# A gated delta rule block on one core: the prologue's order of work written out slot by slot, with the gates and the first inverse in front

**Profile.** One profiled execution on the slowest core, in us unless ns is written; L12 is line 12 of the kernel. 1 busy time (PEld: TensorE's weight loads), 2 busy tenths in 40 slices (PEclk: granted clock), 3 DMA queues, 4 the chain that ended last, 5 costly groups with the idle time before them and its releaser, 6 DMA issues. The chain is left out here.

```text
span 1284.0 us, 27478 instructions
## 1 busy us (share of the span) xinstructions
PE 1170.7 (91%) x9678; PEld 819.6 (64%) x9742; DVE 976.3 (76%) x2605; ACT 920.9 (72%) x2371; POOL 369.4 (29%) x283
## 2 busy tenths in 40 slices
PE   6765899999999999999999999999999998888888
PEld 4343576666666666666666666667666666666666
DVE  4686689857995789768985799578976898687544
ACT  3766977888878877897788887887788776543321
POOL 0001333323333223333233333322333223433200
PEclk9878999999999999999999999999999999999999
DMA  4023110131004200401014100420040101500000
GB/s 149 25 49 71 31 42 10 36 83 38 9 9 93 58 9 6 91 27 42 10 26 92 38 9 9 93 54 12 7 83 19 34 22 52 128 1 2 9 9 18
DMA packets 131112, 51.60 MB, mean 40 GB/s; under 512 B 103296, under 2 KB 123584, under 8 KB 130976
## 3 DMA queue, kind: packets, MB, share of 16 engines
q1 hardware_dynamic: 130976, 49.83, 17.0%
HBM read 35.99 MB, written 13.83 MB: 39 GB/s over the span
## 5 line engine op out<-in xcount | busy, mean ns | idle before, releaser
L925 POOL TENSOR_TENSOR rho<-msq,half 128x4 f32<-128x4 f32 x64 | 65.3, 1020 | 728.8 <-DVE msq L1164 728.8
L1065 DVE SCALAR_TENSOR_TENSOR acc<-raw,cw,acc 128x1024 f32<-128x1024 f32 x192 | 261.1, 1360 | 6.8 <-ACT acc L770 4.6
L519 PE MATMUL l<-hT,wp 128*128 128x512 f32 x472 | 226.5, 603 | 15.3 <-ACT acc L770 9.2
L519 PEld LDWEIGHTS l<-hT,wp 128*128 128x128 f32 x472 | 85.8, 193 | 81.2 <-issue 73.2
L670 PE MATMUL p<-wo,ogT 128*128 128x256 f32 x512 | 127.4, 392 | 0.0
L593 PE MATMUL gb_ps<-wz,hT 128*128 128x512 f32 x256 | 127.0, 618 | 0.0
L921 POOL TENSOR_TENSOR qe<-kq,qe 128x512 f32<-128x512 f32 x64 | 110.9, 1733 | 21.2 <-ACT qe L826 21.2
L914 POOL TENSOR_TENSOR xm<-xc,cst 128x512 f32<-128x512 f32 x64 | 81.6, 1274 | 97.8 <-DMA xc<-x_scratch 92.1
L914 POOL TENSOR_TENSOR xt<-xtc,cst 128x512 f32<-128x512 f32 x64 | 104.2, 1628 | 1.6 <-DMA xtc<-xt_scratch 1.5
L788 ACT ACTIVATE v<-tr,kabs 128x128 f32<-128x128 f32 x240 | 68.6, 369 | 49.7 <-PE tr L530 49.5
L1116 DVE TENSOR_TENSOR prod<-blk,xu 128x126 f32<-128x126 f32 (+35 forms) x488 | 99.9, 246 | 5.5 <-DMA blk<-nt_scratch 4.4
(11 more groups left out here) (234 smaller groups left out, 2525.5 us busy)
## 6 DMA issues: line engine op xcount, KB each, us to landing
wp<-wqkvT SPq DMA_DIRECT2D x64, 128.0 KB, 2.2
wz<-wzT SPq DMA_DIRECT2D x8, 512.0 KB, 4.6
nt_scratch<-xtu SPq DMA_DIRECT2D x8, 512.0 KB, 5.0
blk<-nt_scratch SPq DMA_DIRECT2D x8, 512.0 KB, 3.3
wo<-woutT SPq DMA_DIRECT2D x8, 512.0 KB, 3.5
x_scratch<-xu SPq DMA_DIRECT2D x8, 384.0 KB, 4.9
xt_scratch<-xtu SPq DMA_DIRECT2D x8, 384.0 KB, 5.4
xc<-x_scratch SPq DMA_DIRECT2D x8, 384.0 KB, 4.6
```

The costliest lines, as they stand in the source:

```text
L519: m = pe.matmul(proj_bank(a, hf)[:, :], wp[:, kt, t, :], hT[:, kt, hf * 512:hf * 512 + 512], start=(kt == 0), stop=(kt == KT - 1))
L1065: dve.scalar_tensor_tensor(out=acc[:, a % 2, :], in0=raw[:, a % 2, k:k + S], scalar=cw[:, col, k:k + 1], in1=acc[:, a % 2, :], op0=ALU.mul ...
```

**Old kernel.**

- time, median of 3 runs: 1286.13 us (1283.55 to 1288.13)
- the profiled execution: time, span: 1285.77 us, 1284.0 us
- busy over the span: TensorE, VectorE, ScalarE, GpSimd: 91%, 76%, 72%, 29%
- TensorE busy and granted clock, 30 to 135 us: 70.5 of 105 us, 0.73 to 1.00
- TensorE busy and granted clock, 180 to 200 us: 19.60 of 20 us, 1.00
- VectorE, 180 to 200 us; 220 to 250 us: 18.77 of 20 us; 28.83 of 30 us

**Task.**

```python
# x: 1024 tokens x 256, float32; HK = 16 key heads, HV = 32 value heads, DK = DV = 128
mod = (silu(c) @ wmod).reshape(1, 6, 1, 256)
sa, ca, ga, sb, cb, gb = (mod[:, i] for i in range(6))
ga = (2 * (ga >= 0) - 1) * maximum(abs(ga), 0.25)          # gb likewise
h = layernorm(x) * (1 + ca) + sa
x = x + ga * attn(h)
h = layernorm(x) * (1 + cb) + sb
x = x + gb * ffn(h)                                        # ternary weights, sigmoid(x1) * x2

def attn(h):
    z = h @ W_z.T; beta = sigmoid(h @ W_b.T)
    g = -exp(A_log) * softplus(h @ W_a.T + dt_bias)
    q, k, v = split(silu(causal_conv(h @ W_qkv.T, conv_w)))     # 4 taps for each channel
    q, k = l2norm(repeat(q, 2)), l2norm(repeat(k, 2))
    g = cumsum(g) inside a chunk;  decay[i, j] = exp(g_i - g_j) for j <= i, else 0
    M = strictly_lower((k * beta) @ k.T * decay)
    Ainv = solve_triangular(eye + M, eye, lower=True)
    v_t, k_cum = Ainv @ (v * beta), Ainv @ (k * beta * exp(g))
    for each chunk:
        v_new = v_t - k_cum @ state
        out = q * exp(g) @ state + lower(q @ k.T * decay) @ v_new
        state = state * exp(g_last) + (k * exp(g_last - g)).T @ v_new
    return (norm_weight * rmsnorm(out) * silu(z)) @ W_out.T
```

**Modification.** The ten filling slots s = -11 to -2 no longer follow SLOT: FILL_STEPS writes out, for each of them, the order of steps that every engine takes. Gate logits and decay come ahead of the first tile's taps. The copies of the cumulated gates out of PSUM and the first of the three bf16 pieces move from VectorE to ScalarE, and the two exponentials of the gates go behind the logarithm of the first group. Of the taps only those of tile 5 stand between pieces of the first inverse; those of tiles 6, 7 and 8 stand behind it (the order before had parts of tiles 4 to 7 between pieces, and four taps directly behind). The copies of the modulation move to ScalarE, and VectorE's six operations on the output gates (gab, nwh) move from before slot 0 to the head of slot 7, with other scratch memory. The first projection waits for two of the four pieces of hT instead of all.

```diff
--- before.py
+++ after.py
@@ -48,18 +48,36 @@
 
 INV_CUTS = (0, 4, 7, 10, 12, 14, 16, 18, 21, 24, 27, 31)
 INV_AT = {2: {"va": 0, "vc": 1}, 3: {"va": 2, "vc": 3}, 4: {"va": 4, "vb": 5, "vc": 6}, 5: {"va": 7, "vb": 8, "vc": 9}, 6: {"va": 10}}
-INV_FIRST = {2: {"va": 0, "vb": 1, "vc": 2}, 3: {"va": 3, "vb": 4, "vc": 5}, 4: {"va": 6, "vb": 7, "vc": 8}, 5: {"va": 9, "vb": 10}}
 GROUP_AT = {0: ("dk", "dm", "ln", "ab", "dg"), 1: ("dexp", "ntd"), 3: ("qn",), 6: ("xt",)}
 
 SLOT = ["J.expand", "C.ks", "J.gate", "F.a", "A.p0", "A.dk", "C.og", "F.x", "A.t0", "C.y", "A.dexp", "J.mask", "F.ha", "J.kq", "F.b", "C.ot", "C.o",
         "J.nt", "A.v0", "A.t1", "C.su", "F.hb", "A.tr0", "J.y4", "A.ntd", "A.dm", "J.z", "F.c", "A.va", "J.x4", "A.xt", "A.ln", "A.ab",
         "F.q", "C.yo", "A.vb", "J.y5", "F.d", "A.tr1", "A.t2", "A.qn", "A.p1", "J.x5", "A.silu", "A.dg", "A.vc", "C.rho", "C.fw"]
+FILL_STEPS = (
+    "p0.0 logits p1.0 decay p0.1 p1.1 t0.0 t1.0 t2.0",
+    "gates t0.1 t1.1 t2.1 silu.0 silu.1 split p0.2 p1.2 tr0.0 tr1.0 taken dk tr0.1 tr1.1 p0.3",
+    "dm ln t0.2 t1.2 ab p1.3 dg t2.2",
+    "dexp ntd silu.2 p0.4 p1.4 t0.3 t1.3 t2.3 silu.3 tr0.2 tr1.2 gneg",
+    "t0.4 t1.4 t2.4 p0.5 p1.5 silu.4 tr0.3 tr1.3 modulation inv.0 inv.1 inv.2",
+    "p0.6 p1.6 tr0.4 tr1.4 t0.5 t1.5 t2.5 silu.5 inv.3 inv.4 qn inv.5",
+    "p0.7 p1.7 tr0.5 tr1.5 inv.6 inv.7",
+    "inv.8 inv.9 inv.10",
+    "xt t0.6 t1.6 t2.6 silu.6 p0.8 p1.8 tr0.6 tr1.6",
+    "t0.7 t1.7 t2.7 silu.7 p0.9 p1.9 tr0.7 tr1.7 t0.8 t1.8 t2.8 silu.8",
+)
 FFN0 = G * NC - NC
 
 
 def steps(s):
 
 
+    if s < -1:
+        for step in FILL_STEPS[s + FILL].split():
+            name, _, i = step.partition(".")
+            yield name, (1, int(i or 0)) if name in ("inv", "dk", "dm", "ln", "ab", "dg", "dexp", "ntd", "qn", "xt") else CT + int(i or 0)
+        return
+    if s == NC - 1:
+        yield "signs", 0
     c = s % NC
     n = s // NC + 2
     for step in SLOT:
@@ -79,7 +97,7 @@
             if 0 <= x < SLOTS:
                 yield name, x + CT
         elif 1 <= n <= G:
-            pieces = (INV_FIRST if n == 1 else INV_AT).get(c, {})
+            pieces = INV_AT.get(c, {})
             if name in pieces:
                 yield "inv", (n, pieces[name])
             elif name in GROUP_AT.get(c, ()):
@@ -407,6 +425,7 @@
                 m.then_inc(s_pro["mod"], 1)
 
             def gate_logits():
+                pe.wait_ge(s_pro["hT"], 4)
                 pe.wait_ge(s_in, 16 * 5)
                 for c in range(NC):
                     for kt in range(KT):
@@ -432,6 +451,8 @@
                 for c in range(NC):
                     m = pe.matmul((p0, o_ps)[c // 4][0:HV, (c % 4) * C:(c % 4 + 1) * C], g0[:, c, :], tri, start=True, stop=True)
                 m.then_inc(s_pro["gcs"], 1)
+
+            def gates_taken():
                 pe.wait_ge(s_pro["mask"], 4)
                 pe.wait_ge(s_pro["gcs_sb"], 2)
                 pe.wait_ge(s_pro["split"], 2)
@@ -506,7 +527,7 @@
             pe.wait_ge(s_pro["csil"], 1)
             mod_cols(range(0, 4))
             turn()
-            pe.wait_ge(s_pro["hT"], 4)
+            pe.wait_ge(s_pro["hT"], 2)
 
             def tile_step(name, a):
                 n, par, t, col = place(a)
@@ -514,6 +535,8 @@
                 if name[0] == "p":
                     if hf == 0:
                         pe.wait_ge(s_w[t], 16 * n)
+                    elif a == CT:
+                        pe.wait_ge(s_pro["hT"], 4)
                     pe.wait_ge(proj_taken, 2 * a + hf - (a <= 2 * CT + 1))
                     for kt in range(KT):
                         m = pe.matmul(proj_bank(a, hf)[:, :], wp[:, kt, t, :], hT[:, kt, hf * 512:hf * 512 + 512], start=(kt == 0), stop=(kt == KT - 1))
@@ -682,12 +705,14 @@
                         chunk_step(name, i)
                     elif name in ("a", "b", "c", "d"):
                         ffn(i, name)
-                if s == -FILL:
-                    gate_logits()
-                if s == 2 - FILL:
-                    gates()
-                if s == -6:
-                    modulation()
+                    elif name == "logits":
+                        gate_logits()
+                    elif name == "gates":
+                        gates()
+                    elif name == "taken":
+                        gates_taken()
+                    elif name == "modulation":
+                        modulation()
 
             up(2, 5)
             for t in range(HT):
@@ -735,6 +760,19 @@
 
             def gates():
                 act.wait_ge(s_pro["gcs"], 1)
+                act.activation(gcs_sb, kq_ps[:, 0:NC * HV].rearrange("p (c h) -> p c h", c=NC), ACT.Copy).then_inc(s_pro["gcs_sb"], 1)
+                act.activation(glob[:, 1, :, :], kq_ps[:, NC * HV:2 * NC * HV].rearrange("p (c h) -> p c h", c=NC), ACT.Copy).then_inc(s_pro["gcs_sb"], 1)
+                act.wait_ge(s_pro["gcs"], 2)
+                for i, b in enumerate((p0, o_ps)):
+                    m = act.activation(pieces[0][:, i * 512:(i + 1) * 512], b[0:HV, :], ACT.Copy)
+                m.then_inc(s_pro["split"], 1)
+
+            def modulation():
+                act.wait_ge(s_pro["mod"], 3)
+                act.activation(gab[:, :, :], p0[:, :].rearrange("p (a n) -> p a n", a=2), ACT.Copy).then_inc(s_pro["gate"], 1)
+                act.activation(modc[:, 6:10], gb_ps[:, 6:10], ACT.Copy).then_inc(s_pro["modc0"], 1)
+
+            def gate_factors():
                 act.wait_ge(s_pro["gcs_sb"], 2)
                 act.activation(glob[:, 2, :, :], gcs_sb, ACT.Exp).then_inc(s_pro["gl"], 1)
                 act.activation(glob[:, 3, :, :], glob[:, 1, :, :], ACT.Exp).then_inc(s_pro["gl"], 1)
@@ -874,10 +912,14 @@
                         chunk_step(name, i)
                     elif name in ("ha", "hb", "c", "d"):
                         ffn(i, name)
-                if s == -FILL:
-                    gate_logits()
-                if s == 2 - FILL:
-                    gates()
+                    elif name == "logits":
+                        gate_logits()
+                    elif name == "gates":
+                        gates()
+                    elif name == "modulation":
+                        modulation()
+                    if name == "ln" and i[0] == 1:
+                        gate_factors()
 
             tanh(2, 5)
             evac_pair(3)
@@ -1009,18 +1051,7 @@
                                          op0=ALU.mult, op1=ALU.mult).then_inc(s_pro["g"], 1)
                 dve.scalar_tensor_tensor(out=lnb, in0=ba[:, :, 0:HV], scalar=0.0, in1=sp_l[:, :, 0:HV], op0=ALU.min, op1=ALU.subtract).then_inc(s_pro["lnb"], 1)
 
-            def gates():
-                dve.wait_ge(s_pro["gcs"], 1)
-                dve.tensor_copy(gcs_sb, kq_ps[:, 0:NC * HV].rearrange("p (c h) -> p c h", c=NC)).then_inc(s_pro["gcs_sb"], 1)
-                dve.tensor_copy(glob[:, 1, :, :], kq_ps[:, NC * HV:2 * NC * HV].rearrange("p (c h) -> p c h", c=NC)).then_inc(s_pro["gcs_sb"], 1)
-                dve.wait_ge(s_pro["gcs_sb"], 1)
-                dve.wait_ge(s_pro["lnb"], 1)
-                dve.tensor_tensor(glob[:, 0, :, :], lnb, gcs_sb, ALU.subtract).then_inc(s_pro["glob"], 1)
-
-                dve.wait_ge(s_pro["gcs"], 2)
-                for i, b in enumerate((p0, o_ps)):
-                    m = dve.tensor_copy(pieces[0][:, i * 512:(i + 1) * 512], b[0:HV, :])
-                m.then_inc(s_pro["split"], 1)
+            def gates_split():
                 dve.wait_ge(s_pro["split"], 1)
                 for i, b in enumerate((p0, o_ps)):
                     m = dve.tensor_tensor(low[0:HV, i * 512:(i + 1) * 512], b[0:HV, :], pieces[0][:, i * 512:(i + 1) * 512], ALU.subtract)
@@ -1029,7 +1060,12 @@
                 dve.tensor_copy(pieces[1], low[0:HV, :]).then_inc(s_pro["split"], 1)
                 dve.wait_ge(s_pro["split"], 3)
                 dve.tensor_tensor(pieces[2], low[0:HV, :], pieces[1], ALU.subtract).then_inc(s_pro["split"], 1)
-
+                dve.wait_ge(s_pro["gcs_sb"], 2)
+                dve.wait_ge(s_pro["lnb"], 1)
+                dve.tensor_tensor(glob[:, 0, :, :], lnb, gcs_sb, ALU.subtract).then_inc(s_pro["glob"], 1)
+                dve.wait_ge(s_pro["glob"], 1)
+
+            def gate_signs():
                 dve.wait_ge(s_pro["gl"], 1)
                 dve.tensor_scalar(glob[:, 2, :, :], glob[:, 2, :, :], -1.0, None, ALU.mult).then_inc(s_pro["glob"], 1)
                 dve.wait_ge(s_pro["gl"], 2)
@@ -1037,13 +1073,12 @@
                 dve.wait_ge(s_pro["zero"], 5)
 
             def modulation():
-                dve.wait_ge(s_pro["mod"], 3)
-                dve.tensor_copy(gab[:, :, :], p0[:, :].rearrange("p (a n) -> p a n", a=2)).then_inc(s_pro["gate"], 1)
-                dve.tensor_copy(modc[:, 6:10], gb_ps[:, 6:10]).then_inc(s_pro["modc0"], 1)
                 dve.wait_ge(s_pro["modc0"], 2)
```

(27 more changed lines are left out.)

**Predicted.** The prediction took the chain to the first inverse, and VectorE inside it, to bound the prologue. The inverse ending 15 us earlier, less 6 us given back behind it, made 9 us net: 1277 us, range 1270 to 1282.5 us.

**After the run.** Run time went down by 0.7%.

The changed kernel took 1274.85 us (median of 6 runs, 1273.36 to 1279.22) against 1284.24 us before in the same comparison (6 runs, 1281.63 to 1288.13): ratio 0.993, 95% interval 0.9906 to 0.9955. A second comparison gave 1272.74 against 1286.52 us, ratio 0.9887 (0.9855 to 0.9918). So the change saves 9 to 14 us. The profiled execution took 1274.39 us with a span of 1272.6 us, 11.4 us shorter than before.

A forecast was written before the change was run, and what follows sets the result against it.

The forecast's parts named there:

- The chain bounds the prologue: First 118 us: VectorE and the chain to the first inverse set the time, and savings there shift everything behind.
- The start of the inverse: Before the first inverse: its start moves from 74.2 to 70 us.
- the last product of VectorE ahead of the trip through DRAM to the inverse: In the prologue: it ends at 56 instead of 65.0 us, with blk 9.2 us later.
- The wait for ScalarE's modulation copy ahead of the inverse: VectorE waits while ScalarE copies two tiles and squares two query tiles first, so the inverse starts at 70 us.
- Fewer taps between the pieces of the inverse: Inside the first inverse: with only tile 5's three taps (3.9 us) left, the stretch is 23.6 instead of 34.5 us.
- gave 5 to 6 back behind the inverse: Between inverse and first slot's gate exponential: ScalarE takes about 15 instead of 9.6 us, 5 to 6 us more.
- the sum 15 - 6 = 9 us: Whole prologue: inverse ends 15 us earlier, 6 us are given back behind it, net gain 9 us.
- The output gates: They leave the first inverse and return 3 us of VectorE work to slot 7, expected mostly hidden there.
- The way to the slower side: First slots: late VectorE and ScalarE, blocked queue starts inverse beyond 78 us, about 1291 us; slower by over 0.3%: 0.04.

**Why the prediction was right on the time and wrong on where it comes from.**

**The main cause.** The kernel became 9 to 14 us faster because the chain of steps ahead of the first inverse (VectorE's elimination on the 32x32 blocks) became shorter, and most of the gain is gone when the work that was taken off VectorE at the head of that chain is put back. With the whole change in place except that the copies of the cumulated gates and of their first bf16 piece (2.1 us) went back to VectorE, the kernel took 1280.7 instead of 1272.7 us: 8.0 of the 13.8 us that it was below the kernel before. Part of these 8 us goes with TensorE's granted clock, as told below. With the modulation copies and output gates put back as well it took 1281.85 us. What is left, 4.7 us, is the new order alone. The fewer taps (VectorE's convolution steps) between the pieces of the inverse gave nothing.

**The chain bounds the prologue: right.** The prediction said that VectorE and the chain to the first inverse set the time while TensorE has room, and that what is saved there shifts all that follows. The first chunk's product nt came 12.5 us earlier, and products at 260, 399 and 661 us came 12.6 us earlier as well. The span became 11.4 us shorter.

**The start of the inverse: right in kind, half its size.** Predicted was a start at 70 us instead of 74.2; it was 65.2. The term that was mis-sized is the last product of VectorE ahead of the trip through DRAM to the inverse, forecast to end at 56 us; it started at 50.77 and took 1.23, so it ended at 52.0 us. The wait for ScalarE's modulation copy ahead of the inverse was forecast, and it was there (5.06 us). With VectorE's one operation that needs this copy moved behind the inverse, the wait was 0.40 us and the kernel took 1270.3 us, a gain that is likely but inside the noise. What the prediction had not counted is how a delay of VectorE grows on this chain: with the 2.1 us of gate copies put back that product came 5.9 us later, by the copies, by 1.7 us of waiting for TensorE's sums, and by 2.3 us more of waiting behind a projection that TensorE ran at the lower clock.

**Fewer taps between the pieces of the inverse: right as a duration, wrong as a gain.** The stretch was forecast at 23.6 instead of 34.5 us and measured 24.1 (65.20 to 89.28). The prediction took these 11 us in and gave 5 to 6 back behind the inverse; it was 7 there (16.5 instead of 9.6 us until the gate exponential). The runs show that the placement itself is worth next to nothing. Late taps alone, in the kernel before, ended the inverse 7.9 us earlier and brought the first nt 0.9 us forward, ratio 0.9983 (0.9962 to 1.0004). The whole change with the taps spread again took 1273.8 us and had its first nt 1.6 us earlier than with the late taps. A tap that leaves the inverse has to run behind it, and there ScalarE, which had stood idle for 9.0 us, works off three tiles in a row. So the sum 15 - 6 = 9 us, which is 12.5 us at the mark for which it was made (the first chunk's gate exponential, at 105.81 instead of 118.33 us), has two errors in it that cancel in part: too much credit for the taps, too little for the chain in front. That 9 us stands so near the 9.4 us of the first comparison is partly luck; the second measured 13.8.

**The output gates: right.** Together with the modulation copies they took 3.2 us of VectorE between the pieces of the first inverse. In slot 7, where the five operations on the output gates now stand (239.28 to 241.7 us), they delayed no later product. Their own worth is small: putting them and the modulation copies back on top of the gate copies moved the time from 1280.70 to 1281.85 us, a difference inside the noise of two comparisons.

**The early gate logits: their size is not shown.** With the first slot's order and the wait for hT undone, VectorE began 3.1 us later, the first nt came 1.7 us later, and the kernel took 1276.7 us. The start of VectorE varies by as much between executions that share the new first slot, so neither the 3.1 nor the 1.7 us is a safe price.

**The way to the slower side did not come.** It was a queue that blocks the inverse's start beyond 78 us. It started at 65.2 us, and the longest wait of VectorE between its first gate operation and the inverse was 5.1 us.

**The clock: part of the gain, of a size that stays open.** In the kernel before, TensorE was idle for 3.3 us around 52 us, and then ran its next projection in 3.62 us with a granted clock of 0.50 in 55 to 60 us (1.2 of 2.4 GHz). In the changed kernel the granted clock was 1.00 from 30 to 60 us (2.4 GHz) and such a projection took 1.88 us. With the moved work back and ten unused products in TensorE's gaps, the stretch of 45 to 60 us went from 0.78 to 1.00 and the first nt came 1.2 us earlier, counted from VectorE's start. That is likely too little: the unused products were themselves 1.3 us in the way of the transposes behind them, and the whole kernel took 1277.2 instead of 1281.85 us. Read from the rows, the clock can be more. With only the gate copies put back, the second chunk's nt was 7.5 us late, and of these 0.6, 2.3 and 1.8 us, 4.7 in all, stand behind products at the lower clock. The first of those products (3.49 instead of 1.98 us) ran ahead of the first copy, so that the copies cannot have caused it. The ten executions of that kernel took from 1276.3 us, at a mean granted clock of 0.988, to 1286.2 us, at 0.980; in the thirteen of the kernel before beside it, time and clock did not go together. So the 8 us are the copies and the clock together, and no run separates them.

In the kernel before, the slow projection stood behind a gap of 3.3 us. The Trainium skill ("TensorE: Matmul & The Clock Gate", section "Why this matters for your kernels") says to avoid idle gaps of TensorE between bursts of products, because the clock falls back to half. This case agrees in that each projection of 3.5 or 3.6 us stood behind gaps, ahead of the inverse of 1.1 to 3.3 us; but a gap alone does not decide it, since behind the same gap of 2.05 us a projection took 1.98 us in the changed kernel and 3.49 with the gate copies back.

**What stays open.** How the 4.7 us of the order alone divide among its steps was not measured, apart from the first slot. The size of the whole gain is 9.4 us in one comparison and 13.8 in the other. VectorE's first gate operation stood anywhere from 22.7 to 25.8 us in seven profiled executions that share the new first slot: TensorE's first product started between 9.8 and 12.1 us, and its first projection took 1.88 to 2.92 us. That spread can be part of the difference.

**What to carry to other kernels.**

In a chain over three engines, look for small work of the busiest engine at the head of the chain and give it to one that is waiting there; here a kernel with 2.1 us of copies put back took 8 us longer, some of it by TensorE's lower clock. Moving work from in front of a milestone to behind it does not count as a gain until something that was idle behind it takes it up: add up the stretch to the next point that every order must reach, here the first nt, and not to the milestone. When such a chain has gaps on TensorE, read the granted clock with the durations, since the next product can take twice its time, and compare several executions before a single profile is taken for the price of a step.

**What the runs showed that was not expected.**

**Taps that slow down beside GpSimd.** The ten taps behind the inverse of the changed kernel took 14.82 us, 1.48 each, where a tap alone takes 1.28. On the second profile of the changed kernel the taps that started at 94.3 and 96.7 us took up to 2.37 and 2.17 us. GpSimd expanded the first blocks at that time:

```profile
94.34 1.27 POOL L956 TENSOR_TENSOR xm<-xc,cst 128x512 f32<-128x512 f32 x1 [64.05 <-DMA xc<-x_scratch]
95.72 2.09 POOL L956 TENSOR_TENSOR xt<-xtc,cst 128x512 f32<-128x512 f32 x1
```

The taps before and after took 1.27 to 1.29 us. This is about 2 us that the late taps pay. In the kernel before only four taps stood directly behind the inverse, and they were done before GpSimd began at 118.3 us; but a tap beside GpSimd is slow there too, in the second chunk:

```profile
128.34 1.93 DVE L1065 SCALAR_TENSOR_TENSOR acc<-raw,cw,acc 128x1024 f32<-128x1024 f32 x1
```

The Trainium skill ("GPSIMD Engine Reference", Key points) says that GpSimd shares its SBUF interfaces with VectorE and contends with instructions that read two inputs from SBUF. The tap reads raw and acc, so the trace agrees; no run here took the expansion away to prove it.

**Two microseconds more in the first slot.** With the gate copies back on VectorE the second chunk's nt stood at 132.46 instead of 124.93 us, 7.5 us later, while the first was 5.6 us late. TensorE ran the product with wz in 3.78 instead of 1.98 us in between:

```profile
116.77 3.78 PE L616 MATMUL gb_ps<-wz,hT 128*128 128x512 f32 x4
```

The granted clock was 0.50 between 115 and 120 us, and 1.00 in the changed kernel. That the prologue was late is not the reason: in the kernel before, later still with its first nt at 122.41 us, the second follows after 15.12 us as in the changed kernel (15.13), against 17.10 here:

```profile
137.53 0.69 DVE L1201 TENSOR_TENSOR nt<-kq_ps,at 128x512 f32<-128x512 f32 x1
```

What set the clock there was not tested.
